# Three group norms of a four-layer spectral kernel: the first transform reads the images as they are, scale and mean are put in behind it

**Profile.** How to read it: one execution, slowest core, us unless ns; L and a number is a source line. 1 busy time by engine, 2 the same in 40 slices (tenths; PEclk the granted TensorE clock), 3 DMA queues, 4 the chain that set the end, 5 groups by cost and what they waited for, 6 DMA issues and landing times.

```text
span 829.4 us, 22582 instructions; the slowest of 8 cores (807.6 to 829.4 us)
## 1 busy us (share of the span) xinstructions
PE 645.9 (78%) x9292; PEld 471.6 (57%) x9292; DVE 559.7 (67%) x1587; ACT 237.5 (29%) x591; POOL 329.8 (40%) x482
## 2 busy tenths in 40 slices
PE   0597699989998617976999899973159999377896
PEld 0573555578787517635555787763013333377894
DVE  3979699948538879777999485797843332754452
ACT  0312022223545542120222235755002221131210
POOL 3649198906524575271899166445000000100000
PEclk9899799999658558798999897965559999598999
DMA  7663111130000008621111154200199980088401
GB/s 193 197 85 80 49 42 53 36 92 4 4 4 4 11 1 149 76 61 48 41 55 41 27 134 103 54 2 0 26 233 227 174 146 2 0 171 176 82 12 33
DMA packets 114168, 60.71 MB, mean 73 GB/s; under 512 B 61126, under 2 KB 104753, under 8 KB 113937
## 3 DMA queue, kind: packets, MB, share of 16 engines
q1 hardware_dynamic: 111762, 58.17, 33.8%
q10 hardware_dynamic: 2304, 1.10, 0.6%
HBM read 47.56 MB, written 8.72 MB: 68 GB/s over the span
## 4 chain that ended last, share of the span: by engine, by line
PE 59%; DVE 23%; POOL 5%; issue 3%; SPq 3%; ACT 3%; DMA 3%; ACTq 1%; DVEq 0%; POOLq 0%
PE bank L1185 6%; PE bank L1151 5%; PE bank L1381 4%; PE bank L1302 3%; PE bank L1399 3%; PE bank L1270 3%; PE bank L1281 3%; PE bank L1129 3%; PE bank L1317 3%; PE bank L1322 2%; DVE low_columns L445 2%; DVE low_columns L406 2%; PE bank L1164 2%; PE bank L1257 2%; PE bank L1214 2%
## 5 line engine op out<-in xcount | busy, mean ns | idle before, releaser
L792 POOL TENSOR_TENSOR columns<-columns 128x128 f32<-128x128 f32 (+1 forms) x264 | 119.0, 452 | 49.3 <-DVE columns L1562 47.3
L1562 DVE TENSOR_TENSOR columns<-bank,columns 128x384 f32<-128x384 f32 (+1 forms) x264 | 124.2, 543 | 8.3 <-PE bank L1151 8.2
L685 POOL TENSOR_TENSOR columns<-columns 128x132 f32<-128x132 f32 (+4 forms) x70 | 52.8, 754 | 117.0 <-DVE columns L1612 90.0
L804 POOL TENSOR_TENSOR low_columns<-low_columns 128x8 f32<-128x8 f32 (+1 forms) x32 | 65.6, 2054 | 17.2 <-DVE low_columns L379 12.4
L350 PE MATMUL bank<-low_columns 128*128 128x8 f32 (+2 forms) x72 | 15.1, 330 | 65.3 <-DVE low_columns L406 51.5
L1151 PE MATMUL bank<-columns,low_columns 96*128 96x384 bf16 (+1 forms) x264 | 60.6, 331 | 5.0 <-DVE columns L1562 1.6
L954 ACT ACTIVATE columns<-bank,low_columns 128x128 f32<-128x128 f32 x128 | 48.0, 455 | 39.4 <-PE bank L1270 30.8
L1185 PE MATMUL bank<-columns 128*32 128x128 f32 (+1 forms) x1584 | 57.2, 277 | 2.1 <-POOL columns L792 1.9
L842 POOL MEMSET columns<- 128x4160 f32 x1 | 3.6, 3564 | 125.8 <-DVE low_columns L1793 125.8
L1510 DVE TENSOR_TENSOR columns<-columns,bank 128x1024 f32<-128x1024 f32 x42 | 48.0, 1214 | 6.7 <-PE bank L1110 6.7
L350 PEld LDWEIGHTS bank<-low_columns 128*128 128x128 f32 x72 | 13.4, 262 | 67.5 <-DVE low_columns L406 32.8
(11 more groups left out here) (217 smaller groups left out, 1370.1 us busy)
## 6 DMA issues: line engine op xcount, KB each, us to landing
x_tiles<-scratch_x SPq DMA_DIRECT2D x28, 268.0 KB, 7.3
columns<-in_w3r SPq DMA_DIRECT2D x14, 520.0 KB, 5.7
columns<-in_w3i SPq DMA_DIRECT2D x14, 520.0 KB, 7.5
columns<-scratch_xb SPq DMA_DIRECT2D x32, 192.0 KB
scratch_xn<-columns SPq DMA_DIRECT2D x8, 512.0 KB, 3.7
columns<-scratch_xn SPq DMA_DIRECT2D x8, 512.0 KB, 10.9
x_tiles<-scratch_x SPq DMA_DIRECT2D x32, 67.0 KB, 5.4
low_columns<-in_x SPq DMA_DIRECT2D x4, 512.0 KB, 7.6
```

What stands on the lines that cost most here:

```text
L685: link(nc.gpsimd.tensor_tensor(o, a, b_, op), gp, "pool")
L792: nc.gpsimd.tensor_tensor(form(1), form(0), form(1), add).then_inc(S["comb_ready"], 1)
L804: nc.gpsimd.tensor_tensor(r, r, at(ROOT, [[0, n]]), ALU.pow).then_inc(S["rstd_ready"], 1)
L1562: v.tensor_tensor(sb[:, o:o + n], bank[(0, 1, 2, 7)[c % 4]][:, 0:n], sb[:, x:x + n], mult).then_inc(S["bx_ready"], 1)
```

**Timings so far.**

| | us |
|---|---|
| three timed runs | 828.58, 835.33, 845.33 (median 835.33) |
| the profiled execution | 831.19, span of its slowest core 829.4 |
| the eight cores' spans | 807.6 to 829.4 |
| TensorE busy | 645.9 (78%) |
| VectorE busy | 559.7 (67%) |
| GpSimd busy | 329.8 (40%) |
| ScalarE busy | 237.5 (29%) |

**Reference program.**

```python
def _gn(v, G=32, eps=1e-5):
    B_, H_, W_, C_ = v.shape
    g = v.reshape(B_, H_, W_, G, C_ // G)
    m = jnp.mean(g, axis=(1, 2, 4), keepdims=True)
    s = jnp.var(g, axis=(1, 2, 4), keepdims=True)
    return ((g - m) / jnp.sqrt(s + eps)).reshape(v.shape)
...
x = x + _L0_conv_ref(_gn(x), ...)   # spectral attention over 32 heads, then a two-layer spectral MLP
x = x + _L1_conv_ref(_gn(x), ...)   # the same form with other weights
x = x + _L2_conv_ref(_gn(x), ...)   # upsample, filter, leaky relu, filter, downsample
x = x + _L3_conv_ref(_gn(x), ...)   # rfft2, mix 32 channels at every frequency, irfft2
```

**Modification.** In layers 0, 1 and 3 the first transform reads `XR`. The group's reciprocal deviation is spread to one value for each pixel column (`LINE`, a matmul against a spread copy of the statistics), and multiplies the tables of the second transform; the group's mean is subtracted at frequency 0 of the first transform's result. The first transform is placed in the instruction streams before and between the rounds of the norm. In layers 0 and 1 the normalised images are still written, 20 groups by VectorE and 12 by ScalarE, one instruction for each group. In layer 3 ScalarE alone copies the first transform's result, and weight chunks are requested in another order and into other places.

```diff
+        DNC, DNS = YK, YK + 512
...
+        WB6 = G3 + 65 * 96
+        WB = (WB0, WB0 + NW, WB0 + 2 * NW, WB0 + 3 * NW, X3, XR + NO * W, WB6, WB0)
+        assert XR + NO * W + NW <= ST and NPIX <= NW and CENTRE + NI * 32 <= WB0 and WB6 + NW <= YM and U <= WB0 and WB0 + 3 * NW <= GG
         Y3_BANK = (0, 1, 6, 7)
-        G3_DVE = tuple(range(1, 16, 2))
-        G3_BANK = (0, 1, 6, 7)
...
+        def pe_by_line(at_, spread):
+            return nc.tensor.matmul(bank[7][:, at_ + LINE:at_ + LINE + 1], sb[:, spread:spread + 128], sb[:, CST + C_ONE:CST + C_ONE + 1], start=True, stop=True)
+
+        def dve_spread(spread, first, second):
+            return nc.vector.tensor_tensor(at(spread, [[4, 32], [1, 4]]), first, second, add)
+
+        def line_mean_out(dve, sign=1.0):
+
+            dve.wait_ge(S["std_ready"], rounds["rstd"])
+            return nc.vector.tensor_scalar(sb[:, MN + LINE:MN + LINE + 1], bank[7][:, MEAN + LINE:MEAN + LINE + 1], sign, None, mult)
...
+            if by_line:
+                pe_by_line(MEAN, LINE_MEAN)
+                last = pe_by_line(VAR, LINE_VAR)
...
+                last = dve_spread(LINE_VAR, at(VS, [[2, 32], [0, 4]]), at(VS + 1, [[2, 32], [0, 4]]))
...
+        UNITS = (0, 1, 2, 3, 4, 5, 7, 6)
+        FOUR_ALONE = NI // 8
+        BEFORE_MEAN, BEFORE_VAR = (5, NI // 4), (6, NI // 4)
+
+        def one_group(o, g):
+            return at(o + 4 * g, [[128, NI], [1, 4]])
+
+        def act_groups(act, k):
+
+            act.wait_ge(S["shift_ready"], k + 1)
+            for g in range(ACT_GROUP, 32):
+                last = nc.scalar.activation(one_group(XA, g), one_group(XR, g), ACT.Identity, bias=sb[:, NB_ + g:NB_ + g + 1], scale=sb[:, RS + g:RS + g + 1])
+            last.then_inc(S["xn_ready"], 1)
...
+        def head_factors(L):
...
+                dve.wait_ge(S["x_last"], (NI // 4 - FOUR_ALONE) * k)
...
+            if k in BY_LINE:
+                dve.wait_ge(S["stats_taken"], rounds["var_in"] + 1)
+                dve_spread(LINE_MEAN, at(ST + 1, [[6, 32], [0, 4]]), at(ST + 4, [[6, 32], [0, 4]]))
+            if k == 3:
+                dve_var_in(dve, 32, by_line=True)
+                dve_rstd(dve, 1, LINE)
+                dve.wait_ge(S["k_loaded"], 16)
+                nc.vector.tensor_scalar(sb[:, CK + K_FB:CK + K_FB + 260], sb[:, CK + K_FB:CK + K_FB + 260], sb[:, RS + LINE:RS + LINE + 1], None, mult).then_inc(S["gn_ready"], 1)
+                link(line_mean_out(dve), dve, "dve")
+                dve.wait_ge(S["g3_ready"], 16)
+                link(nc.vector.tensor_scalar(at(G3, [[1, 32]]), at(G3, [[1, 32]]), sb[:, MN + LINE:MN + LINE + 1], None, sub), dve, "dve")
+                return
+            if k < 2:
+                dve_var_in(dve, 32, by_line=True)
+                dve.wait_ge(S["params_loaded"], 80)
+                head_factors(k)
+                dve_rstd(dve, 33)
+                dve.wait_ge(S["consts_loaded"], 16)
+                nc.vector.tensor_scalar(sb[:, XTAB:XTAB + NTAB], cst(C_XB1, NTAB), sb[:, RS + LINE:RS + LINE + 1], None, mult).then_inc(S["tables_ready"], 1)
+                line_mean_out(dve, -1.0).then_inc(S["line_ready"], 1)
+                nc.vector.scalar_tensor_tensor(sb[:, NB_:NB_ + 32], sb[:, MN:MN + 32], -1.0, sb[:, RS:RS + 32], mult, mult).then_inc(S["shift_ready"], 1)
+                for g in range(ACT_GROUP):
+                    last = nc.vector.tensor_scalar(one_group(XA, g), one_group(XR, g), sb[:, MN + g:MN + g + 1], sb[:, RS + g:RS + g + 1], sub, mult)
+                last.then_inc(S["xn_ready"], 1)
+                dve.wait_ge(S["xn_ready"], 2 * (k + 1))
+                return
...
-            if k < 2:
-                img, grp = [[128, 8], [4, 32], [1, 4]], [[0, 8], [1, 32], [0, 4]]
-                for q in range(4):
-                    x, g = XR + 1024 * q, XA + 1024 * q
-                    link(nc.vector.tensor_tensor(at(g, img), at(x, img), at(MN, grp), sub), dve, "dve")
-                    nc.vector.tensor_tensor(at(g, img), at(g, img), at(RS, grp), mult).then_inc(S["xn_ready"], 1)
-                dve.wait_ge(S["xn_ready"], 4 * (k + 1))
-                return
-            img, grp = [[128, 8], [4, 32], [1, 4]], [[0, 8], [1, 32], [0, 4]]
-            for q in range(4):
-                x, g = XR + 1024 * q, X3 + 1024 * q
-                link(nc.vector.tensor_tensor(at(g, img), at(x, img), at(MN, grp), sub), dve, "dve")
-                nc.vector.tensor_tensor(at(g, img), at(g, img), at(RS, grp), mult).then_inc(S["gn_ready"], 1)
...
-                    sp.wait_ge(S["xn_ready"], 4 * L + q + 1)
+                    sp.wait_ge(S["xn_ready"], 2 * (L + 1))
...
-                elif u == 5:
+                elif u == 4:
                     load_weights(3)
-            sp.wait_ge(S["gn_ready"], 4)
-            load_weights(4)
+                elif u == 6:
+                    load_weights(4)
+            sp.wait_ge(S["out2_psum"], NU)
+            load_weights(6)
+            sp.wait_ge(S["gn_ready"], 1)
             sp.wait_ge(S["g3_psum"], 16)
             load_weights(5)
             for c in range(NS):
-                if c + 6 < NS:
-
-                    sp.wait_ge(S["y3_psum"], 3 * (c + 1))
-                    load_weights(c + 6)
+                if c == 0:
+
+                    sp.wait_ge(S["y3_psum"], 3)
+                    load_weights(7)
...
-                    gp.wait_ge(S["xn_ready"], 4 * (L + 1))
+                    gp.wait_ge(S["shift_ready"], L + 1)
...
-                whole_round(act, "act", 32)
+                def columns_copy(i):
+
+                    act.wait_ge(S["g_psum"], NU * L + i + 1)
+                    o = GG + 512 * UNITS[i]
+                    nc.scalar.activation(sb[:, o:o + 512], bank[i % 2][:, :], ACT.Copy).then_inc(S["g_ready"], 1)
+
+                act.wait_ge(S["lines_stored"], 16)
+                for i in range(BEFORE_VAR[L]):
+                    columns_copy(i)
+                act_std(act, 33)
+                for i in range(BEFORE_VAR[L], NU):
+                    columns_copy(i)
+                act.wait_ge(S["line_ready"], L + 1)
+                act.wait_ge(S["g_ready"], NU * (L + 1))
+                constant = at(GG, [[128, NI]])
+                nc.scalar.activation(constant, constant, ACT.Identity, bias=sb[:, MN + LINE:MN + LINE + 1]).then_inc(S["g_fixed"], 1)
+                act_groups(act, L)
...
-                act.wait_ge(S["lines_stored"], 16)
-                for u in range(NU):
-                    k = L * NU + u
-                    act.wait_ge(S["g_psum"], k + 1)
-                    nc.scalar.activation(sb[:, GG + u * 512:GG + u * 512 + 512], bank[u % 2][:, :], ACT.Copy).then_inc(S["g_ready"], 1)
...
-
             for u in range(16):
-                if u in G3_DVE:
-                    continue
                 act.wait_ge(S["g3_psum"], u + 1)
-                nc.scalar.activation(at(G3 + 2 * u, [[1, 2], [32, 2], [96, 65]]), pat(G3_BANK[u % 4], 0, [[130, 2], [65, 2], [1, 65]]), ACT.Copy).then_inc(S["g3_ready"], 1)
+                nc.scalar.activation(at(G3 + 2 * u, [[1, 2], [32, 2], [96, 65]]), pat(u % 4, 0, [[130, 2], [65, 2], [1, 65]]), ACT.Copy).then_inc(S["g3_ready"], 1)
+            act_std(act, 1, LINE)
...
-                whole_round(pe, "pe", 32)
+                def columns_of(i):
+
+                    u, k = UNITS[i], L * NU + i
+                    if L == 0:
+                        pe.wait_ge(S["x_loaded"], 64)
+                    elif u < FOUR_ALONE:
+                        pe.wait_ge(S["x_done"], 2 * L)
+                    else:
+                        pe.wait_ge(S["x_last"], (NU - FOUR_ALONE) * (L - 1) + i - FOUR_ALONE + 1)
+                    if i >= 2:
+                        pe.wait_ge(S["g_ready"], k - 1)
+                    for j in range(4):
+                        for half in range(2):
+                            o = XR + 128 * (4 * u + j) + 64 * half
+                            last = mm(bank[i % 2][64 * half:64 * half + 64, 128 * j:128 * j + 128], sb[:, o:o + 64], cst(C_FA, 128), start=True, stop=True)
+                    last.then_inc(S["g_psum"], 1)
+
+                for i in range(BEFORE_MEAN[L]):
+                    columns_of(i)
+                pe_mean(pe, 32)
+                for i in range(BEFORE_MEAN[L], BEFORE_VAR[L]):
+                    columns_of(i)
+                pe_var(pe, 32, by_line=True)
+                for i in range(BEFORE_VAR[L], NU):
+                    columns_of(i)
...
-                for u in range(NU):
-                    k = L * NU + u
-                    pe.wait_ge(S["xn_ready"], 4 * L + u // 2 + 1)
-                    if u >= 2:
-                        pe.wait_ge(S["g_ready"], k - 1)
-                    for j in range(4):
-                        n = 4 * u + j
-                        last = mm(bank[u % 2][:, 128 * j:128 * j + 128], sb[:, XA + 128 * n:XA + 128 * n + 128], cst(C_FA, 128), start=True, stop=True)
-                    last.then_inc(S["g_psum"], 1)
```

(116 more changed lines are left out.)

2 lines of the change are left out of this document (removed).

**After the run.** The edit saved 3.7% of the run time.

The changed kernel took 799.57 us (median of four runs, 797.87 to 806.94). Its ratio to the kernel before is 0.963, with a 95% interval of 0.951 to 0.975, so 3.7% less time. On the kernel before's 835.33 us that is 31 us; with a fourth run of 873.22 us its median is 840.33 us. Some executions are slower as a whole, with a lower granted clock on the cores of one die, and the ratios here compare the others. The profiled execution took 800.23 us; its slowest core, number 4, has a span of 798.4 us, and the eight spans reach from 779.4 to 798.4 us. Busy times moved little: TensorE 631.8 us (645.9 before), VectorE 543.4 (559.7), ScalarE 249.7 (237.5), GpSimd 325.8 (329.8).

The account below looks back on a forecast made before the run. The prediction took TensorE's waits for VectorE's group norm as the place where the change acts. Layer 3's start 16, weight transfers 1, layer 1 5 and layer 0 0 sum to 22 us, from 835.3 to 813 us, range 800 to 826.

Parts of the forecast that it names:

- Layer 3's start: Layer 3, statistics to second transform: first transform and ScalarE's copies run beside the statistics, second transform near 720, 16 us less.
- Weight transfers beside layer 3's products: Layer 3's products: fewer weight transfers during them may give 1 us more.
- weights that crowd layer 3's instruction loads: Layer 3, part of the opposite case, with 4 us lost in each of layers 0 and 1: 827 us; within 2% 0.28.
- Layer 1: Layer 1: statistics by image move by 2 us, head factors no longer follow (about 3 us); last product making X2 5 us earlier.
- Layer 0: Layer 0: what the split norm saves is lost to the held-back mean round; 0 us, between 3 lost and 5 won.
- ScalarE's copies, held by the store of the filter lines: Layer 0: copies wait for the store; five units ahead of the mean round hold it from 19 to about 27 us.
- the split normalising: Normalising split between two engines, stated for layer 1: about 6 us in place of 9.8.

**Why the prediction was right in direction and too small.**

The forecast was 813 us, 22 us less than before; the measured ratio means 31 us less, and the median of 799.57 us lies just under the low end of the range given. The main cause of the measured gain is layer 3. The mean span of the eight cores fell by 26.8 us, and layer 3 is 22.4 us of it (24.7 by medians). There the first transform no longer waits for the norm, and fewer weight transfers run beside the products. Layer 3's part of the change alone, on the kernel before, shortened layer 3 by 22.1 us and took 810.92 us, where the kernel before took 827.59 beside it (ratio 0.977, 0.964 to 0.991).

1. Layer 3's start, forecast 16 us. Right: 16.3. The prediction reasoned that the first transform and its copies would run beside the statistics, with 5 us behind them; on core 4 ScalarE's copies end before the statistics do, and 5.1 us follow (5.7 or 5.8 on six of the others). From statistics to second transform the kernel before takes 28.3 us, the kernel after 12.0, and the kernel after with its transform back behind the norm 21.9. So moving the transform gave 9.9 us, and dropping the normalising pass 6.4 (net of ScalarE making all the copies).

2. Weight transfers beside layer 3's products, forecast 1 us. This is the term that failed, by size: the stretch from the second transform to the end became 8.4 us shorter by the median of the eight cores and 5.8 us by the mean. The trace of the kernel before shows the reason in its waits of TensorE: 8.1 us of "issue" on its slowest core, in pauses in the midst of a row of matmuls, where no semaphore is awaited. The runs show that the traffic makes them. Without the last four chunks' transfers the kernel before has none of these pauses and its stretch falls from 95.1 to 82.1 us; with the requests put late in the kernel after, the pauses rise from 2.4 to 10.5 us and the stretch from 86.6 to 101.8. The three pauses of the kernel before's slowest core (core 6):

```profile
747.53 2.32 PE L1399 MATMUL bank<-columns 128*32 128x64 f32 x71 [1.85 <-issue]
762.34 0.66 PE L1399 MATMUL bank<-columns 128*32 128x64 f32 x10 [3.98 <-issue]
777.36 1.11 PE L1381 MATMUL bank<-columns 128*64 128x130 f32 x15 [2.28 <-issue]
```

   What TensorE lacks in a pause is its next instructions, as far as the traces can tell. In this stretch of the kernel before (core 6) the queue for instructions made 13 transfers of 0.21 MB in all, about 16 KB each, on the same 16 engines that the weights fill.

```profile
q8 instruction: 13, 0.21, 1.1%
```

   On core 6 three of these transfers end at 745.9, 760.7 and 776.0 us, and TensorE goes on at 747.5, 762.3 and 777.4. All 28 pauses of the kernel before, on the eight cores, end 1.3 to 1.7 us behind the end of such a transfer, and so do the 14 of the kernel after and the 27 of the kernel with late requests. The pauses also stand at fixed places: before the 62nd, 188th, 443rd or 696th recorded matmul of the stretch, with steps of 126, 255 and 253, where 13 transfers for 1596 matmuls make 123 a transfer. The third one ends as the weights end (39 to 45 us behind the second transform on the eight cores). No run changed the instruction transfers alone, so this is a reading of the traces and not an experiment. The prediction had named weights that crowd layer 3's instruction loads as a risk of the change; the traces show it as a cost of the kernel before, which the change lowers.

   By the Trainium skill, Runtime: NRT & Kernel Launch, section "Instruction fetch mechanics", an engine's instructions come in blocks of 16 KiB (256 instructions) over a DMA queue of its own, and crossing a block's end is "mostly hidden". The block size agrees with the row (0.21 MB in 13). That the cost is hidden does not hold here: pauses of 0.7 to 5.8 us stand where the weights saturate the engines or have just done so, and the measurement decides.

   Part of the price is the clock. In the 15 us that hold the second pause seven cores of the kernel before have a granted clock of 0.89 and one 0.77, and four cores of the kernel with late requests have 0.67 to 0.68; without the transfers it is 1.00 from the second transform until 65 us later on every core.

3. Layer 1, forecast 5 us. Right: 6.1. On core 4 the statistics by image start 17.8 us after those by group, where the kernel before has 20.6, so 2.8 us come from normalising (5.2 us in place of 9.8, less 1.8 us that copies, head factors and the longer rounds add ahead, where the prediction had 2). The other 3.3 us come behind those statistics, where the head factors no longer stand between the rounds.

4. Layer 0, forecast 0 us. The two halves of that forecast went different ways. That ScalarE's copies, held by the store of the filter lines, hold the mean round until 27 us was right: it ran at 27.3 on the slowest core (23.4 to 29.2 on the eight). With the store issued from ScalarE's queue the copies start at about 18 us and the score products 10.2 us earlier. But the prediction took 6 us for the split normalising, and it took 8.4 to 11.2. The reason is GpSimd: with its large instructions held until normalising was over, the same 20 instructions took 5.2 us on all eight cores, and the score products came 43.6 us after the statistics, where the kernel before has 43.7. So the forecast of 0 holds without GpSimd's instructions beside, and with them the score products start 5.8 us later than before.

   The stage behind it is 3.6 us shorter in these two traces, which leaves a net loss of 2.2 us. That was luck in good part: in the kernel before four of the eight cores have a granted clock of 0.74 in the 20 us behind the start of the score products and take 40.1 us to the skip matmuls, while every core of the kernel after has 1.00 there and takes 35.4 to 36.6. In two other kernels with layer 0 as it was before (layer 3's part alone, half of the weight traffic) the median of this stage is 35.4 us as well.

   The Trainium skill, SBUF — State Buffer, section "SBUF: two separate sides", says that VectorE shares one pair of ports with GpSimd, as an exclusive lock held for a whole instruction, for a VectorE instruction in a mode that uses two ports, or for one with two inputs in SBUF against a GpSimd instruction that reads SBUF. For the `tensor_scalar` of this case the traces agree that GpSimd's work slows it: a row of 20 takes 0.26 us an instruction with GpSimd idle or held, and 0.42 to 0.56 beside its instructions over 128x288. The old duration gave no sign of this. The normalising of the kernel before, `tensor_tensor` with 1024 elements, took 1.22 us in layer 1 with GpSimd idle (the first 1.32, beside the last 0.24 us of a GpSimd instruction over 128x288) and 1.22 to 1.34 in layer 0. But in layer 0 it ran beside GpSimd's small instructions only, and it was GpSimd that lost: three of its first four 32x64 instructions took 1.2 us beside them and 0.3 to 0.4 in the kernel after (core 4). The 128x288 ones began behind the normalising. What a whole row of `tensor_tensor` would have taken beside those no run shows.

The -2.0 us in the rest of layer 1 is within the spread of the cores (229.0 to 239.7 before) and was not followed.

**What to carry to other kernels.**

A norm in front of a linear transform doesn't have to be on its input: scale on the next table and mean on one output make the transform free to run beside the statistics, and here the freedom to move was worth more (9.9 us) than the pass saved (6.4 us net). When an instruction stream is dense and transfers are large, look for waits without a releaser in the midst of matmuls, and price every request by what runs under it; where the requests stood was worth 6 to 8 us here. When work goes from one kind of instruction to another, take its duration from a place where the same neighbours are busy.

**What the runs showed of the hardware that I had not expected.**

- Pauses of TensorE without any wait: 8.1 to 12.0 us in the 95 us behind the second transform of the kernel before, none when the last four weight chunks (about 8 MB) are not transferred. On all cores they lie at the same places of the instruction stream, and each ends 1.3 to 1.7 us behind the end of a 16 KB transfer of the instruction queue.
- Pauses go with a lower granted clock: 0.89 on most cores before, and 0.67 to 0.68 on four cores with late requests, in the 15 us that hold the second pause; 1.00 in the same stretch without transfers. On those four cores 8 us of pauses came with 12.8 us of loss.
- VectorE's `tensor_scalar` over 128x128 f32 took 0.26 us an instruction in a row of 20 alone, and 0.42 to 0.56 us beside GpSimd's `tensor_tensor` over 128x288. GpSimd's 64x32 instructions beside it cost nothing (5.2 us for the 20). ScalarE's groups cost nothing either: 5.2 us, whether they began 0.3 us (layer 1) or 1.5 us (layer 0, GpSimd held) behind VectorE's.
